# A segment maximum by two chained scans instead of two scans and a maximum

## The diff under test

The backward scan takes the forward scan's result as its data in place of the scores, and writes the maximum directly. The separate maximum and its input buffer go. The forward scan now signals `scanned`, the backward one waits for it and signals `mx`, and the load of the next flag rows waits for `mx` in place of `scanned`.

```diff
-            run_f, run_b, smax = (mem[0:2 * H, at + k * 512:at + (k + 1) * 512] for k in range(3))
+            run_f, smax = (mem[0:2 * H, at + k * 512:at + (k + 1) * 512] for k in range(2))
             at += 3 * 512
...
                         if g := at(0):
-                            prior(sp, scanned, g, 2)
+                            prior(sp, mx, g, 2)
                             sp.sem_inc(s.sp_begun, 1)
...
                         t = bank[2][0:2 * H, 0:512]
-                        v.tensor_tensor_scan(run_f, fl[:, 0:512], t, NEG, ALU.add, ALU.max)
-                        v.tensor_tensor_scan(reverse(run_b, 2 * H, 512), reverse(fl[:, 1:513], 2 * H, 512),
-                                             reverse(t, 2 * H, 512), NEG, ALU.add, ALU.max).then_inc(scanned, 1)
+                        v.tensor_tensor_scan(run_f, fl[:, 0:512], t, NEG, ALU.add, ALU.max).then_inc(scanned, 1)
                         v.wait_ge(scanned, done(g))
                         prior(v, back, g, 1)
-                        v.tensor_tensor(smax, run_f, run_b, ALU.max).then_inc(mx, 1)
+                        v.tensor_tensor_scan(reverse(smax, 2 * H, 512), reverse(fl[:, 1:513], 2 * H, 512),
+                                             reverse(run_f, 2 * H, 512), NEG, ALU.add, ALU.max).then_inc(mx, 1)
```

## The computation

```python
src, tgt = (edge_index[0], edge_index[1])
scores = jnp.sum(Q[tgt] * K[src], axis=-1) * SCALE + edge_bias[edge_type]
seg_max = jax.ops.segment_max(scores, tgt, num_segments=num_nodes)
seg_max = jnp.maximum(seg_max, -1000000000.0)
exp_scores = jnp.exp(scores - seg_max[tgt])
seg_sum = jax.ops.segment_sum(exp_scores, tgt, num_segments=num_nodes)
attn = exp_scores / (seg_sum[tgt] + 1e-12)
weighted = V[src] * attn[..., None]
out = jax.ops.segment_sum(weighted, tgt, num_segments=num_nodes)
out = out.reshape(num_nodes, DIM)
return out @ Wo.T + bo
```

## The kernel as it stood

| what | value |
|---|---|
| median of three runs | 2932.83 us |
| profiled execution, its own time | 2934.47 us |
| its span | 2931.5 us |
| mean granted TensorE clock | 0.748 of full speed |
| busy: PE, DVE, ACT, POOL | 65%, 56%, 50%, 53% of the span |
| attention's first gather, and its last | at 1850.1 us, at 2829.1 us |
| gathers in attention (L2520) | 784, of 945 ns mean |
| activations that weigh the values (L3023) | 3136, of 293 ns mean |

### One profiled run, no edit

How to read it: one execution, slowest core, us unless ns; L and a number is a source line. 1 busy time by engine, 2 the same in 40 slices (tenths; PEclk the granted TensorE clock), 3 DMA queues, 4 the chain that set the end, 5 groups by cost and what they waited for, 6 DMA issues and landing times. The chain is left out here.

```text
span 2931.5 us, 50336 instructions
## 1 busy us (share of the span) xinstructions
PE 1908.2 (65%) x13146; PEld 1537.4 (52%) x13242; DVE 1649.7 (56%) x3945; ACT 1466.1 (50%) x5977; POOL 1555.6 (53%) x1612
## 2 busy tenths in 40 slices
PE   4666689984888887777878755255555555555552
PEld 2222269973666666666656654244444444444442
DVE  8999966683444544445444443355555555555534
ACT  2333310023656665666666520366666666666660
POOL 3000000015777777777777700577777777777740
PEclk9999999995878989989898875555555555555555
DMA  2000000014555555555555510222222222222210
GB/s 50 1 0 0 0 9 1 2 50 124 141 140 143 141 143 142 144 143 144 142 143 144 138 34 20 76 71 69 68 71 68 68 70 68 69 70 68 68 39 12
DMA packets 157107, 226.54 MB, mean 77 GB/s; under 512 B 79654, under 2 KB 118597, under 8 KB 157013
## 3 DMA queue, kind: packets, MB, share of 16 engines
q0 software_dynamic: 62720, 180.33, 22.3%
q1 hardware_dynamic: 92525, 44.28, 5.5%
q10 hardware_dynamic: 1768, 0.81, 0.1%
HBM read 215.83 MB, written 9.43 MB: 77 GB/s over the span
## 5 line engine op out<-in xcount | busy, mean ns | idle before, releaser
L2520 POOL DMA_INDIRECT mem<-rows_d,src_i x784 | 768.2, 980 | 255.6 <-issue 237.9
L2520 POOL DMA_INDIRECT mem<-kv_d,src_i x784 | 741.2, 945 | 297.6 <-issue 238.7
L3023 ACT ACTIVATE mem<-mem 128x16 f32<-128x16 f32 x3136 | 632.7, 293 | 3.2
L2742 ACT ACTIVATE mem<-psum,ab 128x512 f32<-128x512 f32 x294 | 201.6, 686 | 400.2 <-PE psum L2689 248.6
L2760 ACT ACTIVATE mem<-mem 128x64 f32<-128x64 f32 x1568 | 383.7, 336 | 0.0
L3004 PE MATMUL psum<-ident,mem 8*128 8x8 f32 x784 | 183.4, 359 | 271.8 <-DVE mem L2941 271.8
L3004 PEld LDWEIGHTS psum<-ident,mem 8*128 8x128 f32 x784 | 174.0, 323 | 298.2 <-DVE mem L2941 298.2
L2714 PEld LDWEIGHTS psum<-mem 128*128 128x128 f32 x1568 | 276.5, 209 | 94.4 <-issue 87.3
L2607 DVE TENSOR_REDUCE mem<-mem 128x8 f32<-128x512 f32 x98 | 67.4, 688 | 420.4 <-ACT mem L2747 420.4
L1142 PE MATMUL psum<-mem 128*125 128x500 bf16 x784 | 209.2, 390 | 144.7 <-DVE mem L1129 121.8
L2689 PE MATMUL psum<-mem,abd 128*128 128x512 f32 x392 | 241.9, 702 | 85.0 <-ACT mem L2742 85.0
(11 more groups left out here) (333 smaller groups left out, 3101.5 us busy)
## 6 DMA issues: line engine op xcount, KB each, us to landing
mem<-rel_d SPq DMA_DIRECT2D x392, 64.0 KB
mem<-rows_d,src_i POOLq DMA_INDIRECT x784
mem<-kv_d,src_i POOLq DMA_INDIRECT x784
win<-split_d SPq DMA_DIRECT2D x392, 7.5 KB
mem<-flag_d SPq DMA_DIRECT2D x196, 8.0 KB
rows_d<-agg SPq DMA_DIRECT2D x3, 627.0 KB
rows_d<-hid SPq DMA_DIRECT2D x3, 627.0 KB
mem<-rows_d SPq DMA_DIRECT2D x1, 1562.5 KB
```

What stands on the lines that cost most here:

```text
L2520: pool.indirect_dma_start(self.rows[u][:, j, 0:self.width], None, self.tab, bass.IndirectOffsetOnAxis(ap=src_i[:, c:c + 1], axis=0)).then_ ...
L2742: act.activation(to, bank[src_bank][:, :], ACT.Relu, bias=ab[:, i:i + 1]).then_inc(out, 1)
L3023: ins = act.activation(out[:, j, c], r[:, j, D + h * HD:D + (h + 1) * HD], ACT.Copy, scale=out[:, j, D + h:D + h + 1])
```

## Forecast, written ahead of the run

GpSimd's gathers were taken to bound the attention pass, with VectorE following with slack. The 98 groups gave 0 us and the drain 0, so no change: 2932.8 us, range 2929.5 to 2936.5.

## Timing with the edit

Change in run time: +0.73%.

The changed kernel takes 2958.11 us (median of 6 runs, 2955.71 to 2963.6), the kernel before beside it 2936.32 us. The ratio is 1.0073, with a 95% interval of 1.006 to 1.0086: 21.8 us slower, with one instruction less in each group.

A forecast was written before the change was run, and what follows sets the result against it.

The forecast's parts named there:

- The pacing engine: Attention pass: GpSimd's gathers set the pace, 1.25 us each, 10.0 us per group of eight; VectorE idles about 4.1 us.
- The drain: End of attention: maximum ready about 0.7 us earlier, hidden behind ScalarE's weighing of group 96 until 2841.67; gain 0.
- No contention from the scan: Attention's gathers: neither removing the maximum nor a backward scan with both operands in SBUF changes their pace; 0 us.
- the strongest way to the other side: Attention: all-SBUF scan holds GpSimd for its whole 1.18 us, 98 groups add 116 us, about 3048 us; slower's chance 0.03.
- The backward scan's duration: VectorE in each attention group: the scan reading the forward result from SBUF was taken at its old 1.18 us.

## Looking back

### Why the prediction was wrong

The forecast was no change, 2932.8 us within 2929.5 to 2936.5; the changed kernel takes 2958.11 us and is 0.73% slower.

**The pacing engine: right, but not "whatever VectorE does".** The prediction took GpSimd's gathers as what paces the attention pass, 10.0 us for eight of them, with VectorE idle 4.1 us a group, so that less work on VectorE would bring nothing. It brought nothing: VectorE was busy 55 us less (1594.3 for 1649.7 us). With the forward result kept in PSUM and the rest of the change in place the kernel took 2938.17 us (1.0007 of the kernel before, 0.9997 to 1.0016).

**The drain: right.** It was to give nothing, as ScalarE's weighing of the group before ends behind the last difference. In the trace after, the last difference is ready 1.11 us ahead of the exponential, for 0.54 before (a gain of 0.57 us, not the 0.7 expected), and the exponential still starts as ScalarE's earlier work ends.

**No contention from the scan: the step that failed, and the main cause.** The prediction held that neither the removal of the maximum nor "a scan with both operands in SBUF should change the pace", since a gather beside the old maximum, which reads two SBUF operands, took the usual 0.94 us. But that gather began at 2306.48 us and the maximum at 2306.75: the gather was first. In the whole trace before, no gather began inside the maximum, so that pair could say nothing about one that does. Another pair of the same group could:

```profile
2303.79 0.32 DVE L2554 TENSOR_TENSOR mem<-iota_l,dcol 128x160 f32<-128x160 f32 x1
2303.92 1.01 POOL L2520 DMA_INDIRECT mem<-kv_d,src_i  x1 [0.30 <-issue]
```

VectorE's one-hot comparison reads two SBUF operands too, this gather began inside it, and it took 1.01 us. In the whole attention pass before, 18 gathers were stretched in this way, by 1.5 us in all.

The backward scan used to read its scores from PSUM; the change gave it two SBUF operands, flags and forward result. A gather that begins inside it is held until it is nearly over. In 97 of 98 groups a gather began inside it; these took 1.169 us on average in place of 0.944, which cost 22 us on the engine that paces the pass. Moving the forward result to PSUM and nothing else took the 22 us away. Putting the maximum back, with the chained scan left, didn't: 2959.34 us.

This was named as the strongest way to the other side, but with 116 us, the whole scan for each group, and the chance of 0.03 was far too low for something that its rows didn't test. The size can be worked out with what the traces after show: the wait is what remains of the scan at the gather's start, less 0.18 us. In mid-pass before, the backward scan stood so:

```profile
2305.53 1.18 DVE L2937 TENSOR_TENSOR_SCAN mem<-mem,psum 8x512 f32<-8x512 f32 x1
```

It ended at 2306.71 and a gather began at 2306.48, so 0.23 us remained. The chained scan can't overlap the end of the first one (it starts 1.24 us behind it and not 1.13) and takes 0.03 us more, so it ends 0.14 us later: 0.37 - 0.18 = 0.19 us, times 98 = 19 us, an estimate beside the measured 22. The one-hot comparison holds a gather for what remains less 0.12 to 0.13 us; with that figure, which the trace before alone gives, the estimate is 24 us.

**The backward scan's duration: missed, and of no weight by itself.** It was taken at its old 1.18 us and took 1.21 us; VectorE has slack for that, and it counted only as 0.03 of the 0.14 us above.

**The rest of the difference.** A smaller share comes through the one-hot comparison: it now stretched 31 gathers in place of 18, by 3.2 us in all for 1.5. The pass before attention came out 2.7 us shorter in its gathers; the change doesn't touch it.

On such contention the Trainium skill says, in "SBUF — State Buffer", section "Who interferes with whom", that a VectorE instruction with two inputs in SBUF contends with a GpSimd instruction that reads SBUF, as its second input comes through the read interface that both share. The traces agree for the indirect gather, whose index column (`src_i`) lies in SBUF: 1.169 us with both of the scan's operands in SBUF, 0.944 us with one of them in PSUM, at the same place in the group.

### What to carry to other kernels

Before an operand of a VectorE instruction moves from PSUM to SBUF, look whether GpSimd issues gathers beside it, and where their starts lie against it; an instruction that is off the critical path can still hold up the engine that is on it. A free PSUM bank for the intermediate removed the cost here (2938.17 us); starting the scans 1.1 us later took back 16 of the 22 us (2942.1 us). As evidence for "no contention" take only pairs of rows in which the instruction at risk began inside the other one.

### What the runs showed of the hardware

- The order of the starts decides. A gather that began at the start of a scan with both operands in SBUF, or just ahead of it, took 0.94 us, and the scan at most 1.26 us in place of 1.21; one that began 0.06 us into the scan took 1.91 us (all in the run with the scans 0.6 us later).
- The hold follows the end of VectorE's instruction: in some 350 stretched gathers that began inside such a scan, in four kernels, the extra time was what remained of it less 0.17 to 0.19 us, and there was none where less remained. Inside the one-hot comparison it was what remained less 0.12 to 0.13 us.
- The Trainium skill, in "SBUF — State Buffer", section "🔬 SBUF: two separate sides", has the first to start take the shared pair for its whole instruction. For the scan the traces agree but for the last 0.18 us; for the gather they differ, and the measurement decides: a scan that began 0.34 us into a gather (2302.31 beside 2301.97) took its usual 1.21 us, and so did all 97 of the changed kernel, which began 0.22 to 0.70 us into one.
- The cost rose and fell again as the scans moved within the 1.25 us from one gather's start to the next: 2958.11 us without delay, 3007.7 us at 0.60 us, 2942.1 us at 1.09 us. That it repeats with this period wasn't measured.
